# A mixture-of-experts kernel: b1 carried as a row of W1, and nine expert tiles run between the last image's steps

**Trace summary.** The page is one execution under the profiler, slowest core; times in us unless marked ns, Lnnn a source line. Parts: engine busy times, 40 slices in busy tenths (PEclk is TensorE's granted clock), DMA queues, the critical chain, the costliest instruction groups (busy, mean ns, idle before and its releaser), DMA issues.

```text
span 320.0 us, 6559 instructions
## 1 busy us (share of the span) xinstructions
PE 266.3 (83%) x1507; PEld 226.3 (71%) x1508; DVE 229.3 (72%) x658; ACT 130.9 (41%) x269; POOL 184.9 (58%) x276
## 2 busy tenths in 40 slices
PE   0376999998999988330299999999999999869996
PEld 0244988987889878230188887877878788559996
DVE  4934575987688576536158888888888988858894
ACT  1322758654674574340022332332332333246661
POOL 0006669698788788878413233233277777788820
PEclk9997999999999999955589999999999999969999
DMA  6665475265442661798224544564544443399922
GB/s 198 179 249 163 184 247 158 76 218 172 148 133 77 226 198 66 216 363 293 89 69 133 172 140 142 179 198 148 174 139 148 148 164 132 137 374 383 402 84 70
DMA packets 32884, 57.51 MB, mean 180 GB/s; under 512 B 4766, under 2 KB 23982, under 8 KB 32622
## 3 DMA queue, kind: packets, MB, share of 16 engines
q1 hardware_dynamic: 24256, 39.76, 38.9%
q0 software_dynamic: 4656, 14.46, 12.0%
q10 hardware_dynamic: 3950, 3.04, 3.0%
HBM read 38.45 MB, written 20.63 MB: 185 GB/s over the span
## 4 chain that ended last, share of the span: by engine, by line
PE 61%; POOL 12%; DMA 8%; DVE 7%; issue 5%; SPq 4%; ACT 2%; DVEq 0%; ACTq 0%; POOLq 0%
PE bank L1234 31%; PE both L1266 8%; PE both L1094 6%; POOL rows_in L659 5%; PE bank L1103 4%; PE both L1219 3%; POOL w_lo L630 2%; PE bank L1258 2%; SPq L365 2%; PE bank L1192 2%; POOL rstd L645 2%; DMA w_raw<-w1T 2%; DMA pair<-by_token 1%; DMA work<-consts 1%; DMA rows_in<-pads 1%
## 5 line engine op out<-in xcount | busy, mean ns | idle before, releaser
L1234 PE MATMUL bank<-w_hi,xT 128*128 x312 | 107.4, 409 | 1.4 <-DVE xT L1013 1.4
L1234 PEld LDWEIGHTS bank<-w_hi,xT 128*128 128x128 f32 x312 | 59.2, 190 | 14.9 <-issue 2.1
L1234 PE MATMUL bank<-w_lo,xT 128*128 x156 | 62.2, 399 | 0.0
L563 ACT ACTIVATE e_b<-e_b 128x512 f32<-128x512 f32 x39 | 24.7, 633 | 84.5 <-DVE e_b L1021 84.5
L1094 PE MATMUL both<-gray_r,front_w 128*128 128x512 f32 x144 | 42.3, 444 | 15.3 <-DVE gray_r L779 15.3
L630 POOL TENSOR_TENSOR w_lo<-w_raw,w_hi 128x256 fp32r<-128x256 f32 x64 | 48.7, 793 | 0.0
L1094 PEld LDWEIGHTS both<-gray_r,front_w 128*128 128x128 f32 x144 | 29.3, 212 | 21.6 <-issue 12.8
L710 POOL DMA_INDIRECT by_token<-e_a,work x20 | 19.5, 977 | 38.2 <-DVE work L1011 37.2
L710 POOL DMA_INDIRECT by_token<-work x19 | 18.6, 976 | 27.4 <-DVE work L1011 25.6
L1021 DVE TENSOR_TENSOR e_b<-bank,b_all 128x512 f32<-128x512 f32 x39 | 26.9, 691 | 9.8 <-issue 5.2
L1234 PEld LDWEIGHTS bank<-w_lo,xT 128*128 128x128 f32 x156 | 29.9, 192 | 5.4
(11 more groups left out here) (147 smaller groups left out, 511.6 us busy)
## 6 DMA issues: line engine op xcount, KB each, us to landing
w_raw<-w1T SPq DMA_DIRECT2D x16, 512.0 KB, 4.3
pair<-by_token SPq DMA_DIRECT2D x16, 512.0 KB, 6.1
shared<-x SPq DMA_DIRECT2D x8, 768.0 KB, 6.9
e_in<-rows_in SPq DMA_DIRECT2D x38, 129.0 KB, 2.1
b_all<-b SPq DMA_DIRECT2D x8, 512.0 KB, 9.2
resid<-work SPq DMA_DIRECT2D x8, 256.0 KB, 3.8
work<-resid SPq DMA_DIRECT2D x16, 128.0 KB, 2.4
out<-result ACTq DMA_DIRECT2D x16, 128.0 KB, 2.6
```

What stands on the lines that cost most here:

```text
L563: act.activation(e_b[:, p], e_b[:, p], ACT.Tanh, scale=0.5).then_inc(S["e_sig_made"], 1)
L1234: last = pe.matmul(ps[:, :], xT_e[:, p, g, k, :], (w1_hi, w1_lo)[f][:, ds(off + k * 2 * H + col, H)], start=(n == 0), stop=(n == 3 * KD - 1))
```

**Timings so far.**

| what | before |
|---|---|
| time, median of 3 runs | 323.23 us (321.14 to 324.52) |
| the profiled execution: its own time, and its span | 321.79 us, 320.0 us |
| TensorE (PE) busy | 266.3 us, 83% |
| VectorE (DVE) busy | 229.3 us, 72% |
| GpSimd (POOL) busy | 184.9 us, 58% |
| ScalarE (ACT) busy | 130.9 us, 41% |
| chain that ended last | PE 61%, POOL 12%, DMA 8%, DVE 7% of the span |

**Reference program.**

```python
def _L0_ffn_ref(x, Wg, W1, b1, Wo, bo):          # x: layer-normed rows
    gate_scores = softmax(einsum('btd,ed->bte', x, Wg))
    topk_val, topk_idx = top_k(gate_scores, 2)   # normalised to sum 1 -> comb
    out = 0
    for e in range(8):
        h = einsum('btd,hd->bth', x, W1[e]) + b1[e]      # D = 256, 2H = 1024
        a, b = split(h, 2, axis=-1)
        eo = einsum('bth,dh->btd', a * sigmoid(b), Wo) + bo
        out = out + eo * comb[..., e:e + 1]
    return out
h = tok(x)                                        # gray, two 3x3 filters, |.| summed / 2
h = h + attn(layernorm(h))
h = h + ffn(layernorm(h))
```

**Modification.** Two things change. First, the additions of b1 behind the products go. A normalised row has a mean of zero over its 256 values, so its last value is minus the sum of the others; the last column of W1 is subtracted from all the others, its place takes b1, and the last value of every normalised row is set to 1 (Wg has its last column subtracted in the same way, with 0 in its place). So b1 is no longer loaded for 128 partitions; instead the last column of each expert's W1 is, and VectorE subtracts it from each of the 16 chunks before they are split. ScalarE's tanh and VectorE's gated product now read the products from PSUM.

Second, the counts of the first four images, known in step 7, give nine tiles (the least number of full tiles that four images can fill) whose rows are all there. Tile 0 runs in step 8, tiles 1, 2 and half of 3 in step 9, the rest of 3 in step 10, tiles 4 to 8 after it; the second table, made behind the last image's ranks, covers the other 30. The nine tiles use one pair of PSUM banks, the others two. The sums' bias moves from GpSimd to VectorE.

```diff
+SOON_IMAGES = 4
+SOON = -(-(SOON_IMAGES * SIZE * TOP - EXPERTS * (P - 1)) // P)
+LATE = MAX_TILES - SOON
...
+            e, k = divmod(c, KD)
+            if k == 0:
+                if e == EXPERTS - 1:
+                    sp.wait_ge(S["conv_done"], 2 * IMAGES)
+                elif e >= 2:
+                    sp.wait_ge(S["w1_based"], KD * (e - 1))
+                sp.dma_start(base_of(e), w1T[D - 1, e, :].partition_broadcast(P)).then_inc(base_in[e % 2], 16)
+                sp.dma_start(w1_raw(c), w1T[0:P, e, :]).then_inc(w1_in[c % NW], 16)
+            else:
+                sp.dma_start(w1_raw(c)[0:P - 1], w1T[P:D - 1, e, :]).then_inc(w1_in[c % NW], 16)
+                sp.dma_start(w1_raw(c)[P - 1:P], b1[e:e + 1, :]).then_inc(w1_in[c % NW], 16)
...
+        def load_next(j):
+            r = row_of(sp, j)
+            sp.wait_ge(S["e_T"], j - 1)
+            sp.wait_ge(S["e_row_made"], j - 1)
+            load_rows(sp, r, j % 2)
...
             if s == IMAGES:
-                sp.wait_ge(S["xT_done"], IMAGES)
                 sp.wait_ge(S["conv_done"], 2 * IMAGES)
-                sp.wait_ge(S["v_made"], IMAGES)
-                load_b1(range(0, EXPERTS - 1))
+                sp.wait_ge(S["tables_made"], 1)
+                for n in range(NX):
+                    sp.wait_ge(scattered[n], 16 * 4 * len(range(n, SOON_IMAGES, NX)))
+                for j in range(2):
+                    load_rows(sp, row_of(sp, j), j)
             if s == IMAGES + 1:
-                sp.wait_ge(scattered[(NX - 1) % NX], 64 * scatters(NX - 1))
-                load_b1(range(EXPERTS - 1, EXPERTS))
+                load_next(2)
+                load_next(3)
...
+        for j in range(4, 7):
+            load_next(j)
         sp.wait_ge(S["pads_set"], 1)
         for e in range(0, EXPERTS, 2):
             zero_behind(sp, e)
-        first_rows(sp, 0)
-        sp.wait_ge(padded[1], 16 * EXPERTS // 2 + 1)
-        def load_next(j, p):
-            r = row_of(sp, j)
-            sp.wait_ge(S["e_T"], j - 1)
-            sp.wait_ge(S["e_row_made"], j - 1)
-            load_rows(sp, r, p)
-        for j in range(2, 4):
-            load_next(j, j % 2)
+        for j in range(7, SOON):
+            load_next(j)
+        sp.wait_ge(S["tables_made"], 2)
+        sp.wait_ge(S["regions_zeroed"], 16 * (MAX_TILES - LEAST_TILES))
+        sp.wait_ge(padded[0], 16 * EXPERTS // 2)
+        sp.wait_ge(padded[1], 16 * EXPERTS // 2)
+        for n in range(NX):
+            sp.wait_ge(scattered[n], 16 * 4 * scatters(n))
+        for j in range(SOON, SOON + 4):
+            load_next(j)
...
         def split_high(c):
-            act.wait_ge(w1_in[c % NW], 16 * (c // NW + 1))
+            act.wait_ge(S["w1_based"], c + 1)
...
+                cols = slice(0, D - norm)
+                last = act.activation(dst[:, t, cols], rows[:, t, cols], ACT.Identity, bias=shift_by[:, norm, t:t + 1],
...
+        def e_gate(j, p, b, first=False):
+            act.wait_ge(S["e_b_done"], j + 1)
+            if not first:
+                act.wait_ge(S["e_out_made"], j - 1)
+            act.activation(e_b[:, p], b[:, :], ACT.Tanh, scale=0.5).then_inc(S["e_sig_made"], 1)
...
+                pool.memset(xn2[u % NX][:, :, D - 1], 1.0)
...
+        e_scatter(0)
         split_low(CHUNKS - 3)
+        e_scatter(1)
         scatter(u - 1)
+        e_scatter(2)
         scatter(u)
-        split_low(CHUNKS - 2)
-        split_low(CHUNKS - 1)
...
-        def c_bias(t):
-            for half in range(2):
-                if t or half:
-                    pool.wait_ge(S["c_biased"], 2 * t + half)
-                pool.tensor_scalar(bias_part, bo_all[:, half * P:(half + 1) * P], wsum[:, t:t + 1], None, ALU.mult)\
-                    .then_inc(S["c_bias_part"], 1)
-                pool.wait_ge(S["c_bias_part"], 2 * t + half + 1)
-                row = res_in[:, t * D + half * P:t * D + (half + 1) * P]
-                pool.tensor_tensor(row, row, bias_part, ALU.add).then_inc(S["c_biased"], 1)
...
+        for j in range(3, MAX_TILES):
+            e_scatter(j)
+            if j in (3, 4):
+                split_low(CHUNKS - 5 + j)
...
+        def w1_base(c):
+            e, k = divmod(c, KD)
+            dve.wait_ge(w1_in[c % NW], w1_in_of(c))
+            dve.wait_ge(base_in[e % 2], 16 * (e // 2 + 1))
+            rows = slice(0, P - k)
+            dve.tensor_tensor(w1_raw(c)[rows], w1_raw(c)[rows], base_of(e)[rows], ALU.subtract).then_inc(S["w1_based"], 1)
+        def e_low(j, p, et):
+            dve.wait_ge(S["e_hi"], j + 1)
+            dve.scalar_tensor_tensor(e_row[:, j:j + 1], e_in[:, p, D:D + 1], tile_e[:, j:j + 1], e_in[:, p, D + 1:D + 2],
+                                     ALU.not_equal, ALU.add).then_inc(S["e_row_made"], 1)
+            dve.tensor_tensor(xT_e[:, p, 1], et.rearrange("p (k n) -> p k n", k=KD),
+                              xT_e[:, p, 0].bitcast(F32), ALU.subtract).then_inc(S["e_split"], 1)
+        def e_product(j, p, a):
+            dve.wait_ge(S["e_sig_made"], j + 1)
+            dve.wait_ge(S["e_a_done"], j + 1)
+            if j >= 4:
+                dve.wait_ge(e_stored[j % 4], 16 * (j // 4))
+            dve.scalar_tensor_tensor(e_out[j % 4], e_b[:, p], 1.0, a[:, :], ALU.add, ALU.mult).then_inc(S["e_out_made"], 1)
...
+            if s < IMAGES:
+                for c in SPLIT_AT[s]:
+                    w1_base(c)
+            if s == SOON_IMAGES + 3:
+                soon_table()
+            if s == IMAGES:
+                w1_base(CHUNKS - 4)
+            if s == IMAGES + 1:
+                e_low(1, 1, soon_et[1])
+                e_product(0, 0, ps_a[0])
+            if s == IMAGES + 2:
+                e_low(3, 1, soon_et[1])
+                e_product(2, 0, ps_a[0])
...
+                    dve.tensor_tensor(wg_sb[:, :, :], wg_sb[:, :, :], wg_base[:, :].unsqueeze(1).broadcast_to([P, KD, EXPERTS]),
+                                      ALU.subtract).then_inc(S["wg_based"], 1)
...
-            dve.tensor_tensor(e_b[:, p], ps_b[p][:, :], b1_all[:, ds(off + H, H)], ALU.add).then_inc(S["e_b_made"], 1)
-            dve.wait_ge(S["e_a_done"], j + 1)
-            if not first:
-                dve.wait_ge(e_stored[b], stored)
-            dve.tensor_tensor(e_a[b], ps_a[p][:, :], b1_all[:, ds(off, H)], ALU.add).then_inc(S["e_a_read"], 1)
-            dve.wait_ge(S["e_a_read"], j + 1)
-            dve.wait_ge(S["e_sig_made"], j + 1)
-            dve.scalar_tensor_tensor(e_a[b], e_b[:, p], 1.0, e_a[b], ALU.add, ALU.mult).then_inc(S["e_out_made"], 1)
...
+        def c_bias(t):
+            dve.wait_ge(c_res[t % 2], 16 * (t // 2 + 1))
+            row = res_in[:, t * D:(t + 1) * D]
+            dve.scalar_tensor_tensor(row, bo_all[:, :], wsum[:, t:t + 1], row, ALU.mult, ALU.add).then_inc(S["c_biased"], 1)
...
+        def half(j, p, need, ps, col, done, read, free):
+            off = (need - KD) * 2 * H
+            pe.wait_ge(S["w1_lo_made"], need)
+            pe.wait_ge(S["e_split"], j + 1)
+            if not (isinstance(free, int) and free == 0):
+                pe.wait_ge(S[read], free)
+            for n, (g, f, k) in enumerate(three(range(KD))):
+                last = pe.matmul(ps[:, :], xT_e[:, p, g, k, :], (w1_hi, w1_lo)[f][:, ds(off + k * 2 * H + col, H)],
+                                 start=(n == 0), stop=(n == 3 * KD - 1))
+            last.then_inc(S[done], 1)
+        def soon_gate_half(j, p, need):
+            half(j, p, need, ps_b[0], H, "e_b_done", "e_sig_made", j)
+        def soon_half(j, p, need):
+            half(j, p, need, ps_a[0], 0, "e_a_done", "e_out_made", j)
...
+            if s in (IMAGES + 1, IMAGES + 2):
+                j = 2 * (s - IMAGES) - 1
+                need = chunks_for(j)
+                soon_gate_half(j, 1, need)
...
+            if s == IMAGES:
+                w1_base(CHUNKS - 3)
+            if s == IMAGES + 1:
+                w1_base(CHUNKS - 2)
...
+        e_low(4, 0, soon_et[0])
+        e_product(3, 1, ps_a[0])
...
+        e_low(5, 1, soon_et[1])
+        e_product(4, 0, ps_a[0])
...
+        w1_base(CHUNKS - 1)
+        for j in range(5, SOON):
+            if j + 1 < SOON:
+                e_low(j + 1, (j + 1) % 2, soon_et[(j + 1) % 2])
+            e_product(j, j % 2, ps_a[0])
...
+                if s == IMAGES:
+                    e_transpose(0, 0, soon_et[0])
...
+                    pe.wait_ge(S["h_made"], 2 * IMAGES)
+                    need = chunks_for(0)
+                    soon_gate_half(0, 0, need)
...
-            if s >= IMAGES and live(s - 2):
+            if s == IMAGES:
                 xn2_transpose(s - 2)
-            if not live(s - 1) and live(s - 3):
+                soon_half(0, 0, need)
+                e_transpose(1, 1, soon_et[1])
+            if s == IMAGES + 1:
+                soon_half(1, 1, need)
+                e_transpose(2, 0, soon_et[0])
+                need = chunks_for(2)
+                soon_gate_half(2, 0, need)
```

(206 more changed lines are left out.)

187 lines of the change are left out of this document (71 added, 116 removed).

**Forecast.** It took a chain of small steps on all engines to bound the drain, and TensorE the tile stage. Its terms were 323 - 27 + 4 + 4 + 4 = 308 us; it predicted 307 us, range 299 to 317.

**Effect.** Change in run time: +34.0%.

| | before | after |
|---|---|---|
| time, median | 322.97 us (321.14 to 324.52) | 432.56 us (431.61 to 433.98) |
| ratio to before | | 1.340, 95% interval 1.332 to 1.348 |
| span of the profiled execution | 320.0 us | 432.2 us |
| TensorE busy | 266.3 us, 83% | 282.9 us, 65% |
| VectorE busy | 229.3 us, 72% | 201.6 us, 47% |

A forecast was written before the change was run, and what follows sets the result against it.

The forecast's parts named there:

- the dearest case that it considered: Images and drain: subtractions delay image chains by 24 us, clock stays 0.50, tiles win 13 us: 334 us; chance of slower 0.08.
- Most fits into VectorE's idle time; I add 4 us: Front: sixteen subtractions add 24 us to VectorE, busy 15.7 of 20 us; only 4 us were added to the time.
- the 1.49 I priced: Front: one 128x1024 subtraction on VectorE was taken as 1.49 us, so sixteen as 24 us.
- The drain has 23 idle us: From 130 to 160 us, after the last image, TensorE was about 23 us idle; nine tiles were to go there.
- the nine tiles there for 8 us: Drain: 4 us because it can't take all nine tiles, 4 us because four tiles push back the last images' steps.
- The gain from the tile stage: Tile stage: nine of 39 tiles leave it at 3.0 us each, which shortens it by 27 us.

**Why the prediction was wrong.**

The forecast was 307 us (299 to 317; its sum gave 308) and faster; the measured time is 432.6 us, 34% slower. The front, the drain, the tiles and the sums are the four parts of the span, cut at the last convolution product and at the first products of the tiles and of the sums.

**Main cause: each expert's second W1 chunk is loaded as 127 rows and one row.** The prediction counted the new loads as free and spoke of no transfer's shape; this term was missing from its sum, and from the dearest case that it considered (334 us) as well. With 127 rows split into 112 and 15 and all else kept, the changed kernel takes 333.8 us instead of 432.6. With 127 rows and one loaded in the kernel before, and nothing else of the change, that kernel takes 429.0 us (one execution) instead of 321.2. So the shape costs 99 of the 110 us in one direction, and 108 us in the other. The trace shows how: while such a transfer runs, the DMA engines are busy for 0.07 of their time and move 27 GB/s, as if one of 16 worked, so its 508 KB take about 19 us, an estimate; and transfers that SyncE issues behind it stand until it has moved on: the 4 KB row of b1 takes 8 to 19 us to issue, 11 in the median, and six halos (border rows of an image) 11 to 12 us instead of 4 in five of seven cases. The convolution needs the halos, and TensorE waits for them 85.4 us in the front, against 2.7 us before; in the drain it waits 25.1 us for the rows of an early tile that were queued behind such a pair (1.4 us with 112 and 15 rows). TensorE's granted clock falls to 0.50, its lower level of 1.2 GHz, while it has nothing to do. On this the Trainium skill, "DMA: Bandwidth & Descriptors", section "Why a DMA increments its semaphore by 16 and not by 1", says that a hardware-issued transfer uses the largest number of engines up to 16 that divides the size of the slowest dimension on both its sides, and names 127 partitions as a case of one engine. The trace agrees: 0.07 busy and 27 GB/s with 127 rows, gone with 112 and 15.

**"Most fits into VectorE's idle time; I add 4 us" was mis-sized: it is 16 to 19 us.** VectorE had 4 idle us in each 20, and the 16 subtractions were taken to fill them. Sixteen passes of the same shape, added to the kernel before with none of the rest but the splits of W1 one step later, cost 16.5 us; the front grew by 13.6 us in it; narrowing the subtractions from 1024 to 8 columns (the change with 112 and 15 rows) gives 17.9 us back, or 18.6 by its faster executions. One takes 1.22 us in the median and 1.40 on average in the front, less than the 1.49 I priced, so most of their 20 to 22 us is on the path. The waits show where: VectorE works in order, and its pass is written ahead of the step that sums a new image's edges, from which the statistics of its layer norm come. With the passes added, GpSimd waits 40.6 us instead of 33.1 for these statistics, and ScalarE, which makes the normalised rows, 18.5 instead of 7.6 us for GpSimd. The passes also slow GpSimd beside them: its splits of W1 go from 0.81 to 0.99 us each. How much of the price is VectorE's order and how much GpSimd's longer splits, no run separates. The Trainium skill, "SBUF — State Buffer", section "SBUF: two separate sides", says that a VectorE instruction with two SBUF inputs and a GpSimd instruction that reads SBUF take a shared port in turn, whole instructions at a time. The longer splits agree (0.81 to 0.99 us); no run here shows the port itself.

**"The drain has 23 idle us" was read as room; it was mostly waiting.** The sum put the nine tiles there for 8 us. In the change with 112 and 15 rows the drain takes 81.2 us against 50.2, 31 us more. The window of the drain, from the last convolution to the first product of the tile stage, before and then with 112 and 15 rows (us; TensorE, its weight loads, VectorE, ScalarE, GpSimd; clock, DMA share, GB/s):

```profile
109.00:159.20 50.20, 23.71 (x167) 21.13 (x165) 26.38 (x150) 17.32 (x40) 38.58 (x59) 0.76 0.62 200
```

```profile
123.00:204.00 81.00, 58.98 (x291) 48.39 (x291) 48.27 (x196) 26.61 (x59) 47.57 (x67) 0.87 0.39 122
```

TensorE was idle 26.5 us in it before and is still idle 22.0 us: only some 4 us of the gaps were filled, and its busy time grew by 35 us. The tiles were added to the chain. Of the 35 us, 27 are nine tiles at the 3.0 us of the tile stage; a slower clock can account for the rest. What TensorE waits for there, from 112 to 204 us:

```profile
PE both L1268 <- DVE xT_e L850: 12.7, 6, 3.0
PE bank L1233 <- DVE earlier L960: 2.2, 1, 2.2
```

The first line is the early tiles' own hand-over, transpose to ScalarE to VectorE to product, in engines that also run the last images' steps in order. With the subtractions narrowed to 8 columns as well, the drain was 68.4 us, so about 13 of the 31 us go with the subtractions. TensorE's window of that drain:

```profile
112.00:181.00 69.00, 52.45 (x296) 43.12 (x295) 42.55 (x194) 26.55 (x59) 47.16 (x68) 0.98 0.46 143
```

Its granted clock is 0.98 there against 0.87, its busy time 52 us against 59, and it is idle 17 us. With 10 of the 12 products of each early tile left out instead, the whole kernel lost 11 to 14 us of the 21 us that these products take. So the remaining 18 us of the drain's growth are in large part the tiles' own products; the exact shares of products, clock and waiting stay open.

**The gain from the tile stage was right.** The nine tiles were to save 27 us. From the first product of the tile stage to the first of the sums it is 94.7 us instead of 126.0, 31 us less: 28.8 us between the first and the last tile product, and 2.5 us because the sums start sooner behind them. The drain and the subtractions took it back, even with 112 and 15 rows in place of the 127: +13.5 front, +31.0 drain, -31.3 tiles, -0.7 sums make +12.5 us against before.

**What to carry to other kernels.**

When one row is to be replaced in a load of 128, look at the number of rows that are left: on this kernel a transfer of 127 rows ran at 27 GB/s and held up transfers behind it in its queue, and 112 and 15 rows did not. Idle time of an engine counts as room only where the new work can start when the gap opens; with engines that run in order, look at what ends each gap before work is put into it. Price an added pass at nearly its full length if it stands between one image's result and the next one's start (here 16 to 19 of 20 to 22 us).

**What the hardware showed that I had not expected.**

- A transfer of 127 rows of 4 KB is issued in 0.3 us, but the next one in its queue takes 8 to 20 us to issue (9.8, 12.4 and 19.8 us for a single row of 4 KB), and a small one further back can stand too (7.8 us for one halo), while the image between them was issued in 0.7 us. The queue's time is charged to the innocent transfer: the line to suspect is one ahead of it.
- VectorE's pass over 128 x 1024 in SBUF took 1.20 to 1.77 us where GpSimd's splits of W1 ran in the same steps, and these rose from 809 to 985 ns on average. In the change itself, where GpSimd worked a third of the time, no pass took over 1.23 us. With the subtractions narrowed to 8 columns the splits were back at 807 ns.
